# A decoder layer's MLP: second product with the Gelu's output as the stationary operand

## The chip, the cores and the metric

One core of one Trainium2 chip. The metric is the device time of one execution in microseconds, here the median of three runs. All tensors of the part that is looked at are fp32.

## The reference, cut to what matters

The layer is latent attention, self-attention, cross-attention, an MLP with a layer norm behind it, and a mixture of 16 experts, for 64 batches of 128 tokens of width 128. The change lies in the MLP (width 512 inside) and its bias:

```python
h = jax.nn.gelu(x @ ffW1 + ffb1, approximate=False)   # [64,128,512]
ff = h @ ffW2 + ffb2                                  # [64,128,128]
x = layer_norm(x + ff, g3, b3)
# then: out = residual + x, a layer norm of that, and router logits = normed @ router_w.T
```

## The kernel before

Everything stays in SBUF: X (the residual) and Y (the MLP's input and residual) hold all 64 batches, tokens on the partitions. Each engine has its own instruction stream; they meet only in semaphores. A `Signal` f["name"] counts how often a thing was done, and `at(n)` is the count after n times.

The MLP runs over 16 quads (QW = 4 batches, so 512 rows), in software-pipelined steps s. `runs(d)` asks whether quad s+d exists. `mlp_steps` unrolls the first and last steps, `mlp_loop` runs steps 4 to 13 as a loop with two steps in its body, p being 0 or 1. In step s, in this order:

- TensorE (`mlp_pe_step`): transposes of the rows of quad s+1 into B0, the first half of PB (L973); transposes back of quad s-1's output into B3 (L979); the first product, four chunks of 128 hidden units by 512 rows into SS (L986), with the transposes of the normed rows t2 of quad s-3 into B1f, the second half of PB (L992), after the second chunk; the router's logits of quad s-3 into B0 (L1001); the second product (L1008), w_f2 stationary and the Gelu's output moving, so that the output has its 128 features on the partitions and the quad's 512 rows along the bank B2.
- ScalarE (`mlp_act_step`): copy of the transposed rows to yT (L1016); four Gelus with the bias b_f1 (L1021), behind the second the copies of the transposed t2 to tT and T (L1027, L1028); the output from B2 with the bias b_f2, a value per partition, to oT (L1033).
- VectorE (`mlp_dve_step`): for quad s-1 the sum of B3 and Y into rb (L1039), mean and variance (L1044, L1049); for quad s-2 the same of X (L1055, L1061); then norm and gain of quad s-1 (L1066, L1070), t2 of quad s-2 (L1078), the shift (L1083), the logits with their bias for quad s-3 (L1087), and the sum into X (L1093).
- GpSimd (`mlp_pool_step`): the two inverse deviations (L951, L953) for quads s-1 and s-2, and a copy of the rows of quad s+2 to yb (L964), from which TensorE transposes.

The order within each engine is written out by hand. Steps -2 to 0 lie between the last steps of the pairs' stage before (`pair_steps`; its lines here are L582 to L594 on TensorE, L706 on ScalarE, L780 and L832 on VectorE, L884 to L896 on GpSimd). Steps 16 to 18 lie between the first steps of the expert stage, whose gates VectorE computes in `gate_stages` (L1133 and following). L370 and L462 belong to the first stage, the latent attention. All weights are loaded by SP's queue at the start.

Of the kernel before, what the change touches and what calls it, by code (L numbers as in the profile page):

```python
# [11 lines left out]
ALU = mybir.AluOpType  # L12
ACT = mybir.ActivationFunctionType
# [3 lines left out]
B, S, D = 64, 128, 128  # L17
# [6 lines left out]
QW = 4  # L24
NQ = B // QW
# [32 lines left out]
def apart(eng):  # L58

    eng.nop(nofuse=True)  # L60


def decoder_kernel(nc, a, out):
    ctx = ExitStack()
    with ctx:
        def sb(name, shape, dt=F32):
            return ctx.enter_context(nc.sbuf_tensor(name, shape, dt))
# [9 lines left out]
        Y = sb("Y", [128, B, D])  # L77
# [3 lines left out]
        id32 = sb("id32", [128, 128])  # L81
# [22 lines left out]
        w_f1 = sb("w_f1", [128, FF])  # L104
        w_f2 = sb("w_f2", [128, FF // 128, D])
        b_f1 = sb("b_f1", [128, FF // 128])
        b_f2 = sb("b_f2", [128, 1])
        gb = sb("gb", [128, 6, D])
        w_rt = sb("w_rt", [E, D])
        w_r = sb("w_r", [128, E])  # L110
        b_r = sb("b_r", [128, E])
# [797 lines left out]
        def pair_loop(eng, step, cross):  # L909
            first = NP * cross + 4  # L910
            with eng.Fori(0, (NP - 8) // 4) as t:
                for p4 in range(4):
                    step(eng, p4, lambda d: cross, *(4 * t + (first + p4 + d) for d in AHEAD), None)

        fn = ["y", "yT_ps", "yT", "h_ps", "h", "o_ps", "o", "b_ps", "r", "st", "ag", "ve", "rs", "n", "g",
              "f", "x2", "st2", "ag2", "ve2", "rs2", "n2", "t_ps", "t", "l_ps", "l"]
        f = {n: Signal(sem(f"mlp_{n}")) for n in fn}
        Vf = V[:].rearrange("p a c r -> p (a c r)")
# [13 lines left out]
        ve4b = sb("ve4b", [128, QW])  # L932
        rs4b = sb("rs4b", [128, QW])
        NHC = FF // 128

        tT = QKT[:].rearrange("r a b t g k -> r (a b t g k)").bitcast(F32)[:, 0:2 * QW * 128].rearrange(
            "r (a n) -> r a n", a=2)
# [18 lines left out]
        def mlp_pool_step(po, s, p, runs):  # L956
# [4 lines left out]
            if runs(2):  # L961
                po.wait_ge(f["yT_ps"].sem, f["yT_ps"].at(s + 1))
                apart(po)
                po.tensor_copy(yb[:, p], Y[:, bass.ds(QW * (s + 2), QW), :]).then_inc(f["y"].sem, 1)  # L964

        def mlp_pe_step(pe, s, p, runs):
            q = 1 - p
            if runs(1):
                pe.wait_ge(f["y"].sem, f["y"].at(s + 2))
                pe.wait_ge(f["l"].sem, f["l"].at(s - 3))  # L970
                pe.wait_ge(f["yT"].sem, f["yT"].at(s + 1))
                for b in range(QW):
                    mm = pe.transpose(B0[:, b * 128:(b + 1) * 128], yb[:, q, b, :], id32[:])  # L973
                mm.then_inc(f["yT_ps"].sem, 1)
            if runs(-1):
                pe.wait_ge(f["o"].sem, f["o"].at(s))
                pe.wait_ge(f["r"].sem, f["r"].at(s - 1))
                for b in range(QW):
                    mm = pe.transpose(B3[:, b * 128:(b + 1) * 128], oT[:, q, b * 128:(b + 1) * 128], id32[:])  # L979
                mm.then_inc(f["b_ps"].sem, 1)  # L980
            for c in range(NHC):
                if runs(0):
                    if c == 0:
                        pe.wait_ge(f["yT"].sem, f["yT"].at(s + 1))
                    pe.wait_ge(f["h"].sem, f["h"].at(NHC * s - NHC + c + 1))
                    pe.matmul(SS[:, c].rearrange("p g q -> p (g q)"), w_f1[:, c * 128:(c + 1) * 128],  # L986
                              yT[:, p, :], start=True, stop=True).then_inc(f["h_ps"].sem, 1)
                if runs(-3) and c == 1:
                    pe.wait_ge(f["n2"].sem, f["n2"].at(s - 2))
                    pe.wait_ge(f["t"].sem, f["t"].at(s - 3))  # L990
                    for b in range(QW):
                        mm = pe.transpose(B1f[:, b * 128:(b + 1) * 128], t2[:, b, :], id32[:])  # L992
                    mm.then_inc(f["t_ps"].sem, 1)
            if runs(-3):
                pe.wait_ge(f["t"].sem, f["t"].at(s - 2))
                if runs(1):
                    pe.wait_ge(f["yT"].sem, f["yT"].at(s + 2))
                else:
                    pe.wait_ge(f["l"].sem, f["l"].at(s - 3))
                for b in range(QW):  # L1000
                    mm = pe.matmul(B0[:, b * E:(b + 1) * E], tT[:, p, b * 128:(b + 1) * 128], w_r[:],  # L1001
                                   start=True, stop=True)
                mm.then_inc(f["l_ps"].sem, 1)
            if runs(0):
                pe.wait_ge(f["o"].sem, f["o"].at(s))
                for c in range(NHC):
                    pe.wait_ge(f["h"].sem, f["h"].at(NHC * s + c + 1))
                    mm = pe.matmul(B2[:], w_f2[:, c, :], hT[:, p, c, :], start=(c == 0), stop=(c == NHC - 1))  # L1008
                mm.then_inc(f["o_ps"].sem, 1)

        def mlp_act_step(act, s, p, runs):
            q = 1 - p
            if runs(1):
                act.wait_ge(f["yT_ps"].sem, f["yT_ps"].at(s + 2))
                act.wait_ge(f["h_ps"].sem, f["h_ps"].at(NHC * s))
                act.activation(yT[:, q, :], B0[:], ACT.Copy).then_inc(f["yT"].sem, 1)  # L1016
            for c in range(NHC):
                if runs(0):
                    act.wait_ge(f["h_ps"].sem, f["h_ps"].at(NHC * s + c + 1))
                    act.wait_ge(f["o_ps"].sem, f["o_ps"].at(s - 1))  # L1020
                    act.activation(hT[:, p, c, :], SS[:, c].rearrange("p g q -> p (g q)"), ACT.Gelu,  # L1021
                                   bias=b_f1[:, c:c + 1]).then_inc(f["h"].sem, 1)
                if runs(-3) and c == 1:

                    act.wait_ge(f["t_ps"].sem, f["t_ps"].at(s - 2))
                    act.wait_ge(f["l_ps"].sem, f["l_ps"].at(s - 4))
                    act.activation(tT[:, p, :], B1f, ACT.Copy)  # L1027
                    act.activation(T[:, bass.ds(QW * (s - 3), QW), :], B1f.rearrange("p (b t) -> p b t", b=QW),  # L1028
                                   ACT.Copy).then_inc(f["t"].sem, 1)
            if runs(0):  # L1030
                act.wait_ge(f["o_ps"].sem, f["o_ps"].at(s + 1))
                act.wait_ge(f["b_ps"].sem, f["b_ps"].at(s - 1))
                act.activation(oT[:, p, :], B2[:], ACT.Identity, bias=b_f2[:, 0:1]).then_inc(f["o"].sem, 1)  # L1033

        def mlp_dve_step(v, s, p, runs, beside=None):
            i = s - 1
            if runs(-1):
                v.wait_ge(f["b_ps"].sem, f["b_ps"].at(s))
                v.tensor_tensor(rb[:], B3[:].rearrange("t (b d) -> t b d", b=QW), Y[:, bass.ds(QW * i, QW), :],  # L1039
                                ALU.add).then_inc(f["r"].sem, 1)  # L1040
                v.wait_ge(f["r"].sem, f["r"].at(s))
                apart(v)
# [335 lines left out]
        def _(pe):  # L1378
# [53 lines left out]
            mlp_steps(pe, mlp_pe_step, 14, NQ + 1)  # L1432

            pe.wait_ge(f["h"].sem, f["h"].at(NHC * NQ))
            pe.wait_ge(f["o"].sem, f["o"].at(NQ))
            pe.wait_ge(f["r"].sem, f["r"].at(NQ))
            moe_pe(pe, -1, 1)
            mlp_steps(pe, mlp_pe_step, NQ + 1, NQ + 3)
# [112 lines left out]
        def _(sp):  # L1551
# [13 lines left out]
            for k, name in enumerate(("q1W", "w1W", "q2W", "w2W")):  # L1565
# [4 lines left out]
            sp.dma_start(w_f2[:], a["L0_xattn_ffW2"].rearrange("(c p) n -> p c n", p=128)).then_inc(s_w2, 16)  # L1570
            sp.dma_start(b_f1[:], a["L0_xattn_ffb1"].rearrange("(c p) -> p c", p=128),
                         allow_slow_non_contiguous=True).then_inc(s_w2, 16)
            sp.dma_start(b_f2[:], a["L0_xattn_ffb2"].rearrange("(p o) -> p o", o=1)).then_inc(s_w2, 16)
            for k, name in enumerate(("g1", "b1", "g2", "b2", "g3", "b3")):
                sp.dma_start(gb[:, k, :], a["L0_xattn_" + name].partition_broadcast(128)).then_inc(s_w2, 16)
            sp.dma_start(b_r[:], a["L0_ffn_router_b"].partition_broadcast(128)).then_inc(s_w2, 16)
            sp.dma_start(w_e[:], a["L0_ffn_expert_w"].rearrange("e h n -> h e n")).then_inc(s_w2, 16)
# [53 lines left out]
```

## Time and profile before

| | us |
|---|---|
| median of 3 runs | 1346.57 (1345.94 to 1346.78) |
| the profiled execution | 1344.5 |
| its span, first to last instruction | 1342.3 |
| busy over the span: TensorE (PE) | 1214.7 (90%) |
| VectorE (DVE) | 1163.6 (87%) |
| ScalarE (ACT) | 982.1 (73%) |
| GpSimd (POOL) | 809.1 (60%) |
| MLP stage | about 948 to 1117 |
| mean granted clock of TensorE | 0.986 of full |

A row of the profile names line, engine, operation, output and inputs, shapes and count, then busy time and the mean of one, then the idle time before it and what ended it. PEld is the loading of weights, which overlaps PE. In names of tiles the numbers are left out (B is B2 or B3, PB holds B0 and B1f, P0 is P, V is the buffer that yb, yT and oT share). A share of busy time is an average over stages with different limits.

### The profile page before, as it was taken

Reading aid. Unit: us, or ns where it says so; the run is one execution under the profiler, and the core shown is the slowest. Engines: PE = TensorE matmul, PEld = TensorE weight load, DVE = VectorE, ACT = ScalarE, POOL = GpSimd, SP = SyncE. Lnnn points to the kernel's source line nnn. Section 1 sums busy time; section 2 is a strip of 40 time slices with the busy share of each in tenths; the row PEclk is TensorE's granted clock in tenths of the full one; section 3 lists DMA queues with packets and bytes.
Section 4 is the critical chain, followed back from the end, with each engine's and each line's share of the span. In section 5 each row is a group of like instructions: output and inputs, shape, how many; then the busy total and the mean of one; then the engine's idle time right before and its main releaser. Section 6 shows DMA issues by size and latency. Waiting matters only on the chain.

```text
span 1342.3 us, 51133 instructions
## 1 busy us (share of the span) xinstructions
PE 1214.7 (90%) x19272; PEld 821.7 (61%) x19272; DVE 1163.6 (87%) x2999; ACT 982.1 (73%) x1912; POOL 809.1 (60%) x1258
## 2 busy tenths in 40 slices
PE   6898988987899999999999999998899998999998
PEld 3666666655677777777777777777455544444443
DVE  5999999987899999998888888886488788999998
ACT  4888888875788888888888888887444445666665
POOL 7888898882366666664444434445434335777776
PEclk9999999998999999999999999998999998999999
DMA  7200000000000000000000000000000000000000
GB/s 180 65 3 2 3 3 3 3 3 2 3 3 3 3 2 3 2 3 14 18 14 18 14 18 14 16 11 3 1 1 0 0 0 9 21 20 19 21 20 22
DMA packets 26107, 18.92 MB, mean 14 GB/s; under 512 B 3904, under 2 KB 23344, under 8 KB 25904
## 3 DMA queue, kind: packets, MB, share of 16 engines
q1 hardware_dynamic: 25024, 15.83, 4.3%
q8 instruction: 153, 2.51, 0.8%
q14 instruction: 50, 0.41, 0.1%
q10 hardware_dynamic: 880, 0.17, 0.1%
HBM read 11.80 MB, written 4.19 MB: 12 GB/s over the span
## 4 chain that ended last, share of the span: by engine, by line
PE 41%; POOL 26%; issue 16%; DVE 10%; ACT 5%; POOLq 1%; DVEq 1%; DMA 0%; ACTq 0%; SPq 0%
PE SS L1199 4%; PE PB L1205 4%; PE B L1008 4%; PE B L1199 4%; PE SS L986 4%; PE SS L1205 4%; POOL rstd L467 3%; DVE negm L747 3%; POOL Y L457 3%; POOL veps L465 3%; PE PB L582 2%; ACT QKT L735 2%; POOL xn L470 2%; PE B L563 2%; POOL r L892 2%
## 5 line engine op out<-in xcount | busy, mean ns | idle before, releaser
L747 DVE TENSOR_REDUCE negm<-SS 128x8 bf16<-128x1024 f32 (+1 forms) x256 | 302.2, 1181 | 37.1 <-PE SS L520 35.3
L884 POOL TENSOR_TENSOR r<-r,mvc 128x256 f32<-128x256 f32 x64 | 39.3, 614 | 217.4 <-DVE mvc L832 217.4
L528 PE MATMUL SS<-mT,sel 32*128 32x128 bf16 (+1 forms) x2048 | 151.4, 223 | 0.2
L532 PE MATMUL SS<-QKT 32*128 32x128 f16 (+1 forms) x2048 | 144.2, 216 | 0.3 <-issue 0.3
L520 PE MATMUL SS<-QKT 32*128 32x128 f16 (+1 forms) x2048 | 100.7, 214 | 18.2 <-DVE negm L747 10.5
L1240 POOL TENSOR_TENSOR P<-P 128x512 f32<-128x512 f32 x64 | 81.1, 1268 | 50.5 <-ACT P L1225 50.5
L532 PEld LDWEIGHTS SS<-QKT 32*128 32x128 f16 (+1 forms) x2048 | 110.6, 112 | 0.6 <-issue 0.5
L528 PEld LDWEIGHTS SS<-mT,sel 32*128 32x128 bf16 (+1 forms) x2048 | 106.8, 111 | 1.7 <-issue 1.1
L520 PEld LDWEIGHTS SS<-QKT 32*128 32x128 f16 x2048 | 71.7, 92 | 45.9 <-DVE negm L747 30.9
L1225 ACT ACTIVATE P<-B,gate 128x128 f32<-128x128 f32 x256 | 69.7, 385 | 34.7 <-PE B L1199 34.7
L1225 ACT ACTIVATE P<-SS,gate 128x128 f32<-128x128 f32 x256 | 69.6, 382 | 23.2 <-PE SS L1199 22.8
L370 DVE SCALAR_TENSOR_TENSOR P<-P,causal 128x1024 f32<-128x1024 f32 x64 | 85.9, 1362 | 0.0
L370 DVE SCALAR_TENSOR_TENSOR T<-T,causal 128x1024 f32<-128x1024 f32 x64 | 85.6, 1358 | 0.0
L664 ACT ACTIVATE T<-SS,maskbias 120x1024 f32<-120x1024 f32 x64 | 71.6, 1118 | 18.5 <-PE SS L532 16.4
L664 ACT ACTIVATE P<-SS,maskbias 120x1024 f32<-120x1024 f32 x64 | 71.6, 1118 | 15.7 <-PE SS L532 13.6
L667 ACT ACTIVATE P<-SS 128x1024 f32<-128x1024 f32 x64 | 65.9, 1029 | 14.0 <-PE SS L532 14.0
L667 ACT ACTIVATE T<-SS 128x1024 f32<-128x1024 f32 x64 | 65.9, 1029 | 10.9 <-PE SS L532 10.9
L551 PE MATMUL B<-P,V 128*32 128x128 f32 (+1 forms) x2048 | 71.0, 280 | 0.0
L551 PE MATMUL B<-T,V 128*32 128x128 f32 (+1 forms) x2048 | 69.5, 276 | 0.6 <-ACT OT L673 0.5
L1199 PE MATMUL SS<-w_e,P 128*128 128x512 f32 x128 | 63.8, 623 | 1.9 <-DVE L L1087 1.9
L735 ACT ACTIVATE QKT<-PB 128x1024 f16<-128x1024 f16 x64 | 65.1, 1017 | 0.4 <-PE PB L638 0.4
L780 DVE TENSOR_TENSOR r<-B,Y 128x256 f32<-128x256 f32 x64 | 27.1, 424 | 42.9 <-PE B L594 42.6
(218 smaller groups left out, 3850.7 us busy)
## 6 DMA issues: line engine op xcount, KB each, us to landing
out_dram<-O SPq DMA_DIRECT2D x64, 64.0 KB, 1.5
cx<-in_ctx SPq DMA_DIRECT2D x32, 120.0 KB, 2.2
mask_rows<-in_mask_Bx1xS2x_bk SPq DMA_DIRECT2D x1, 960.0 KB, 12.7
X<-in_x SPq DMA_DIRECT2D x2, 256.0 KB, 3.2
w_f<-in_L_xattn_ffW SPq DMA_DIRECT2D x2, 256.0 KB, 3.2
gb<-in_L_xattn_g SPq DMA_DIRECT2D x3, 64.0 KB, 4.8
gb<-in_L_xattn_b SPq DMA_DIRECT2D x3, 64.0 KB, 5.3
id<-in_c_ident SPq DMA_DIRECT2D x1, 64.0 KB, 2.0
```

Of the source, the lines that this page charges most:

```text
L370: v.scalar_tensor_tensor(z, z, P_LO, causal[:].unsqueeze(1).broadcast_to([128, 2 * NG, 128]), ALU.max, ALU.min).then_inc(m["clip"].sem, 1)
L520: mm = pe.matmul(SS[:, j % 2, h, 0:nk], QKT[r, 1 - p, b, 0, h, :], QKT[r, 1 - p, b, 1, h, 0:nk], start=not cross(1), stop=(not cross(1) or ...
L528: pe.matmul(SS[0:nkt, 2 + j % 2, h, :], sel[r, NG * bt + h, 0:nkt], mT[r, :], start=True, stop=False)
L532: mm = pe.matmul(SS[0:nkt, 2 + j % 2, h, :], QKT[r, p, bt, 1, h, 0:nkt], QKT[r, p, bt, 0, h, :], start=False, stop=True)
L551: mm = pe.matmul(B2[32 * c:32 * c + 32, b * 256 + g2 * 128:b * 256 + (g2 + 1) * 128], V[0:nk, (p4 + 3) % 4, 8 * b + 4 * g2 + c, 16 * i:16 ...
L664: act.activation(o, src, ACT.Exp, bias=maskbias[:, bass.ds(2 * (s - NP) + b, 1)], scale=SCALE_X).then_inc(pa["exp"].sem, 1)
L667: act.activation(o, src, ACT.Exp, scale=SCALE_X).then_inc(pa["exp"].sem, 1)
L735: act.activation(QKT[:, p, 1].rearrange("r t g k -> r (t g k)"), B0h.rearrange("r t g k -> r (t g k)"), ACT.Copy).then_inc(pa["qkB"].sem, 1)
L747: v.tensor_reduce(negm[:, 2 * u:2 * u + 2, NG * b:NG * b + NG], SS[:, 0:2, :, 0:nk], AX, ALU.max, negate=True).then_inc(pa["max"].sem, 1)
L1199: pe.matmul(bank(m % 2, c), tb[:, m // QW % 2, m % QW, :], w_e[:, 4 * c:4 * c + 4, :].rearrange("p e n -> p (e n)"), start=True, stop=True ...
L1205: pe.matmul(bank(n % 2, c), tb[:, n // QW % 2, n % QW, :], w_e[:, 4 * c:4 * c + 4, :].rearrange("p e n -> p (e n)"), start=True, stop=True ...
L1225: ins = act.activation(sc[:, m % 2, x, :], bank(m % 2, ex // 4)[:, ex % 4 * D:(ex % 4 + 1) * D], ACT.Copy, scale=gate[:, m // QW % 3, m % ...
```

## The change

The second product is turned round: the Gelu's output hT, 128 rows at a time, is the stationary operand and w_f2 the moving one, so each matmul has 128 columns and the output has the rows on the partitions. The four chunks of a batch are accumulated one after the other, batch by batch, into out2[p], which is B2 or B3 in turn. The transposes back, ScalarE's copy with the bias and their semaphores go. The bias comes as a row, repeated on all partitions (gb's seventh), and GpSimd adds it to Y in place, after it has copied the quad's rows to yb. VectorE adds out2 and Y. The transposes of the next quad's rows stand behind the logits, into B1f, from step 1 on; before that (`early`) they are where they were.

```diff
-        b_f2 = sb("b_f2", [128, 1])
-        gb = sb("gb", [128, 6, D])
+        gb = sb("gb", [128, 7, D])
...
+        out2 = (B2[:], B3[:])
...
 def mlp_pool_step(po, s, p, runs):
                 po.tensor_copy(yb[:, p], Y[:, bass.ds(QW * (s + 2), QW), :]).then_inc(f["y"].sem, 1)
+                po.wait_ge(f["y"].sem, f["y"].at(s + 3))
+                apart(po)
+                ys = Y[:, bass.ds(QW * (s + 2), QW), :]
+                po.tensor_tensor(ys, ys, gb[:, 6:7, :].broadcast_to([128, QW, D]), ALU.add).then_inc(f["base"].sem, 1)
...
 def mlp_pe_step(pe, s, p, runs):
-            if runs(1):
+            early = isinstance(s, int) and s < 1
+            def rows():
                 pe.wait_ge(f["y"].sem, f["y"].at(s + 2))
-                pe.wait_ge(f["l"].sem, f["l"].at(s - 3))
                 pe.wait_ge(f["yT"].sem, f["yT"].at(s + 1))
+                if runs(-3):
+                    pe.wait_ge(f["t"].sem, f["t"].at(s - 2))
                 for b in range(QW):
-                    mm = pe.transpose(B0[:, b * 128:(b + 1) * 128], yb[:, q, b, :], id32[:])
+                    mm = pe.transpose((B0 if early else B1f)[:, b * 128:(b + 1) * 128], yb[:, q, b, :], id32[:])
                 mm.then_inc(f["yT_ps"].sem, 1)
-            if runs(-1):
-                pe.wait_ge(f["o"].sem, f["o"].at(s))
-                pe.wait_ge(f["r"].sem, f["r"].at(s - 1))
-                for b in range(QW):
-                    mm = pe.transpose(B3[:, b * 128:(b + 1) * 128], oT[:, q, b * 128:(b + 1) * 128], id32[:])
-                mm.then_inc(f["b_ps"].sem, 1)
+            if runs(1) and early:
+                rows()
...
             if runs(-3):
                 pe.wait_ge(f["t"].sem, f["t"].at(s - 2))
-                if runs(1):
-                    pe.wait_ge(f["yT"].sem, f["yT"].at(s + 2))
-                else:
-                    pe.wait_ge(f["l"].sem, f["l"].at(s - 3))
+                pe.wait_ge(f["l"].sem, f["l"].at(s - 3))
                 (the logits, as before)
+            if runs(1) and not early:
+                rows()
             if runs(0):
-                pe.wait_ge(f["o"].sem, f["o"].at(s))
-                for c in range(NHC):
-                    pe.wait_ge(f["h"].sem, f["h"].at(NHC * s + c + 1))
-                    mm = pe.matmul(B2[:], w_f2[:, c, :], hT[:, p, c, :], start=(c == 0), stop=(c == NHC - 1))
+                pe.wait_ge(f["r"].sem, f["r"].at(s - 1))
+                for b in range(QW):
+                    for c in range(NHC):
+                        if b == 0:
+                            pe.wait_ge(f["h"].sem, f["h"].at(NHC * s + c + 1))
+                        mm = pe.matmul(out2[p][:, b * 128:(b + 1) * 128], hT[:, p, c, b * 128:(b + 1) * 128],
+                                       w_f2[:, c, :], start=(c == 0), stop=(c == NHC - 1))
                 mm.then_inc(f["o_ps"].sem, 1)
...
 def mlp_act_step(act, s, p, runs):
 (the copy to yT from B0 or B1f, behind the Gelus from step 1 on)
-            if runs(0):
-                act.wait_ge(f["o_ps"].sem, f["o_ps"].at(s + 1))
-                act.wait_ge(f["b_ps"].sem, f["b_ps"].at(s - 1))
-                act.activation(oT[:, p, :], B2[:], ACT.Identity, bias=b_f2[:, 0:1]).then_inc(f["o"].sem, 1)
+            if runs(1) and not early:
+                rows()
...
 def mlp_dve_step(v, s, p, runs, beside=None):
-                v.wait_ge(f["b_ps"].sem, f["b_ps"].at(s))
-                v.tensor_tensor(rb[:], B3[:].rearrange("t (b d) -> t b d", b=QW), Y[:, bass.ds(QW * i, QW), :],
+                v.wait_ge(f["o_ps"].sem, f["o_ps"].at(s))
+                v.wait_ge(f["base"].sem, f["base"].at(s))
+                v.tensor_tensor(rb[:], out2[1 - p].rearrange("t (b d) -> t b d", b=QW), Y[:, bass.ds(QW * i, QW), :],
...
-            sp.dma_start(b_f2[:], a["L0_xattn_ffb2"].rearrange("(p o) -> p o", o=1)).then_inc(s_w2, 16)
-            for k, name in enumerate(("g1", "b1", "g2", "b2", "g3", "b3")):
+            for k, name in enumerate(("g1", "b1", "g2", "b2", "g3", "b3", "ffb2")):
```

## Rows read from the trace of the kernel before

**Rows 1.** Windows view, MLP loop: busy PE, PEld, DVE, ACT, POOL; clock

```profile
1020.00:1040.00 20.00, 19.24 (x75) 10.51 (x74) 16.03 (x61) 9.41 (x16) 7.13 (x11) 1.00 0.00 0
```

**Rows 2.** Chain of waits, one loop step: start us, length us, work

```profile
1031.93 0.70 ACT V L1033
1032.67 0.66 PE B L979 x4
1033.33 1.72 PE SS L986 x4
1035.05 0.44 PE PB L992 x4
...
1037.20 0.80 PE PB L1001 x8
1038.00 3.54 PE B L1008 x8
1041.57 0.70 ACT V L1033
```

**Rows 3.** Timeline of TensorE, pairs' stage: start us, length us, instruction

```profile
709.94 0.39 PE L586 MATMUL PB<-w_x,cxT 128*128 128x128 f32 x2
710.17 0.61 PE L594 MATMUL B<-w_o,XO 128*128 128x128 f32 x4
```

**Rows 4.** Groups of instructions (lines view): busy us, mean ns of one, idle before

```profile
L1008 PEld LDWEIGHTS B<-P,w_f 128*128 128x128 f32 x128 | 23.3, 190 | 24.4 <-issue 24.2 <-ACT P L1021 0.2
```

**Rows 5.** Timeline of one loop step, VectorE and GpSimd

```profile
1033.49 0.69 DVE L1039 TENSOR_TENSOR rb<-B,Y 128x512 f32<-128x512 f32 x1 [1.34 <-PE B L979]
...
1038.34 0.69 DVE L1070 TENSOR_TENSOR rb<-nb,gb 128x512 f32<-128x512 f32 x1
...
1038.43 1.07 POOL L964 COPY V<-Y 128x512 f32 x1
...
1038.95 1.40 DVE L1078 TENSOR_SCALAR t<-X,mv8b,rs4b 128x128 f32 x4
...
1041.07 0.69 DVE L1093 TENSOR_TENSOR X<-X,nb 128x512 f32 x1
```

**Rows 6.** The same timeline, narrowed until one instruction of L1078 is left

```profile
1038.95 0.63 DVE L1078 TENSOR_SCALAR t<-X,mv8b,rs4b 128x128 f32 x1
```

**Rows 7.** One line's instructions (source view): count, ns least/median/most

```profile
L964 POOL COPY V<-Y x16: 610/864/1077, 933.2 to 1077.1; 128x512 f32 x10, 128x512 f32<-128x512 f32 x6
...
L1078 DVE TENSOR_SCALAR t<-X,mv8b,rs4b x64: 332/336/634, 973.2 to 1113.4; 128x128 f32 x40, 128x128 f32<-128x128 f32 x24
```

**Rows 8.** Timeline of the latent-attention stage, VectorE and GpSimd

```profile
99.88 1.21 DVE L370 SCALAR_TENSOR_TENSOR P<-P,causal 128x1024 f32<-128x1024 f32 x1
...
106.34 0.62 POOL L462 TENSOR_TENSOR xn<-X,mv 128x256 f32<-128x256 f32 x1
106.50 1.53 DVE L370 SCALAR_TENSOR_TENSOR P<-P,causal 128x1024 f32<-128x1024 f32 x1
```

**Rows 9.** GpSimd's sums of 128x512 over the whole span (lines view)

```profile
L1240 POOL TENSOR_TENSOR P<-P 128x512 f32<-128x512 f32 x64 | 81.1, 1268 | 50.5 <-ACT P L1225 50.5
```

**Rows 10.** Timeline around the MLP's first steps

```profile
948.96 0.61 POOL L884 TENSOR_TENSOR r<-r,mvc 128x256 f32<-128x256 f32 x1 [0.67 <-DVE mvc L832]
...
950.30 2.42 ACT L1021 ACTIVATE P<-SS,b_f 128x512 f32<-128x512 f32 x4
...
951.63 3.60 PE L1008 MATMUL B<-P,w_f 128*128 128x512 f32 x8
...
955.85 0.38 ACT L706 ACTIVATE XO<-PB 128x256 f32<-128x256 f32 x1
```

**Rows 11.** VectorE's timeline: L1039 of steps 2, 3 and 15

```profile
967.70 0.68 DVE L1039 TENSOR_TENSOR rb<-B,Y 128x512 f32<-128x512 f32 x1
...
975.80 0.68 DVE L1039 TENSOR_TENSOR rb<-B,Y 128x512 f32<-128x512 f32 x1
...
1091.32 0.69 DVE L1039 TENSOR_TENSOR rb<-B,Y 128x512 f32<-128x512 f32 x1 [1.43 <-PE B L979]
```

More of the change, by code:

```diff
@@ L913, in pair_loop @@
                     step(eng, p4, lambda d: cross, *(4 * t + (first + p4 + d) for d in AHEAD), None)
-        fn = ["y", "yT_ps", "yT", "h_ps", "h", "o_ps", "o", "b_ps", "r", "st", "ag", "ve", "rs", "n", "g",
+        fn = ["y", "yT_ps", "yT", "h_ps", "h", "o_ps", "base", "r", "st", "ag", "ve", "rs", "n", "g",
               "f", "x2", "st2", "ag2", "ve2", "rs2", "n2", "t_ps", "t", "l_ps", "l"]
@@ L1012, in mlp_act_step, with rows @@
             q = 1 - p
-            if runs(1):
+            early = isinstance(s, int) and s < 1
+            def rows():
                 act.wait_ge(f["yT_ps"].sem, f["yT_ps"].at(s + 2))
                 act.wait_ge(f["h_ps"].sem, f["h_ps"].at(NHC * s))
-                act.activation(yT[:, q, :], B0[:], ACT.Copy).then_inc(f["yT"].sem, 1)
+                act.activation(yT[:, q, :], B0[:] if early else B1f, ACT.Copy).then_inc(f["yT"].sem, 1)
+            if runs(1) and early:
+                rows()
             for c in range(NHC):
@@ L1029, in mlp_act_step @@
                                    ACT.Copy).then_inc(f["t"].sem, 1)
-            if runs(0):
-                act.wait_ge(f["o_ps"].sem, f["o_ps"].at(s + 1))
-                act.wait_ge(f["b_ps"].sem, f["b_ps"].at(s - 1))
-                act.activation(oT[:, p, :], B2[:], ACT.Identity, bias=b_f2[:, 0:1]).then_inc(f["o"].sem, 1)
+            if runs(1) and not early:
+                rows()
         def mlp_dve_step(v, s, p, runs, beside=None):
@@ L1434, in _ @@
             pe.wait_ge(f["h"].sem, f["h"].at(NHC * NQ))
-            pe.wait_ge(f["o"].sem, f["o"].at(NQ))
             pe.wait_ge(f["r"].sem, f["r"].at(NQ))
```

## The prediction

> **What bounds the kernel now.** I looked first at the page's busy slices for the MLP stage (948 to 1117 us); the diff touches nothing else but loads. The windows view of its loop [rows 1] shows TensorE busy 19.24 of 20 us, VectorE 16.03, ScalarE 9.41, GpSimd 7.13, at the full granted clock (1.00, the 2.4 GHz level). Then the chain of waits [rows 2] shows what one step (four batches) is made of: from the start of L979 at 1032.67 to the end of L1008 at 1041.54 TensorE works without a hole, 8.87 us; but ahead of L979 it waits for ScalarE's L1033 (0.70 us), which takes L1008's output. The start of L1039, VectorE's first instruction of a step, gives the period: 975.80 in step 3, 1091.32 in step 15 [rows 11], 115.52 / 12 = 9.63 us. VectorE is second: from L1039 at 1033.49 to the end of L1093 at 1041.76 is 8.27 us, and before its L1039 it idled 1.34 us for L979 [rows 5]. In steps 2 and 3, where its input is there already, L1039 comes after 975.80 - 967.70 = 8.10 us [rows 11]. That is VectorE's own period; with L1087, which step 2 lacks, I take 8.12, and 8.18 in the loop (8.27 less 0.09, by which neighbours' records overlap: L1070 ends 1039.03, L1078 begins 1038.95). In the last steps VectorE has the first two groups' gates as well, and the chain runs through it. So what the MLP gains is how much earlier VectorE starts step 15.
>
> **TensorE.** Of the 9.63 us, 0.76 lie outside the 8.87: 0.44 for the transposes of rows, L973 (four of the form of L992, 0.44 [rows 2]), which stay in another place, and 0.32 of hole, which goes. L979 goes too, 0.66. L1008 was 8 instructions of 512 columns in 3.54 us. It becomes 16 matmuls of 128 columns, 32 instructions, as each fp32 matmul is two here. The nearest rows are L586 and L594, fp32, 128x128 weights against 128 columns, new weights each time: L586's two take 709.94 to 710.17, 0.115 each, L594's four are (0.61 - 0.28) / 3 = 0.11 apart [rows 3]. I take 0.112, the row of the same form: 32 x 0.112 = 3.58. Low end 3.42 (L1008 without the gap behind it, as L986 takes 1.72 for half the work); high end 0.190 an instruction, the length of one weight load of this line [rows 4], if none were hidden. The step: 9.63 - 0.32 - 0.66 + 0.04 = 8.69 us.
>
> The Trainium skill speaks against this split (TensorE: Matmul & The Clock Gate, "Back-to-back issue gap"): sustained pairs of weight load and matmul come every 81 ns at 128 columns but every 131 ns at 512. As an estimate, by that ratio (4 x 81 / 131 = 2.5) the product would grow from 3.42 to 8.5 us and the change would lose some 47 us. Rows 2 and 3 give 4 x 0.112 / 0.43 = 1.04, and I go by them.
>
> The moved transposes go to the second half of PB, behind L1001. They wait for ScalarE's copies of the transposed t2 (L1001 waited for them too) and for a GpSimd copy made a step earlier, so they stall nowhere; queued behind them is the product alone. ScalarE's yT copy (L1016) then lies beside the 3.58 us product, and ScalarE loses L1033: about 4 us of work in a step, no bound. The product now wants all four Gelus in its first 0.9 us instead of one per 0.43 us. In the loop the transposes between give them the time. In step 0 they don't: the four Gelus end at 952.72 behind their table load, the product starts at 951.63 [rows 10] and wants the fourth 3 x 0.22 later, so it waits 0.5 us and ends 0.6 later in all. But L706, at 955.85 [rows 10], then stood behind L1033, which is gone: the last pair of the stage before comes about 0.3 us later. That is the one cost before the loop.
>
> The swapped load (a 64 KB row in place of a column) lies in the first slices beside others and is awaited in the middle of the first stage: nothing, and SP's count of loads is the same. The waits on f["o"] go with L1033. The product's new wait, r(s-1), is met: two banks alternate, and VectorE read that one a step before. VectorE's L1039 waits for the product itself now, without L1033 and L979 between, and for a GpSimd sum made three steps earlier.
>
> **GpSimd, and what it does to VectorE.** Added: one sum of 128x512 fp32 in place, once per quad. By itself it costs 1.27 us (L1240, the same form with other operands [rows 9]). GpSimd has room: 7.13 of 20 us. The sums of steps -2, -1 and 0 fall into the pairs' tail, whose last pairs come to GpSimd with idle time before them; the least of it is 0.67 us, before L884 at 948.96 [rows 10], and what that delays nobody waits for. But in the loop the sum stands right behind L964, and there the rows show a conflict. L964 is issued at 1038.43, while VectorE's L1070 (two operands in SBUF) runs to 1039.03, and takes 1.07 us [rows 5] where 0.61 is its least [rows 7]. VectorE's first L1078 then takes 0.63 us [rows 6] instead of 0.34 [rows 7] and ends at 1039.58, 0.08 behind the copy. The same in the first stage: L370 (two operands in SBUF) takes 1.21 us, but 1.53 when GpSimd's L462 is running at its issue, and ends 1.07 us after L462 has [rows 8]. So a streaming GpSimd instruction and such a VectorE instruction exclude each other, one whole instruction after the other.
>
> The sum will be issued at about 1039.6, in the middle of L1078's four, and gets in behind the one that runs. The next L1078 would have ended 0.35 after the sum's issue and now ends 1.27 + 0.08 after it. VectorE loses 1.0 us a step; L1083 and L1093 want the same access, so nothing fills it. Bounds: 0, if the two were interleaved; 1.36, if GpSimd kept hold from the copy on into the sum (the first L1078 would end 1.35 later, at 1040.94). I take 1.0, as both sides of rows 5 and 6 changed over at an instruction's end.
>
> The Trainium skill has a rule behind this (GPSIMD Engine Reference, "Key points"): GpSimd shares its SBUF interfaces with VectorE and contends with instructions in a two-port mode or with two SBUF inputs. The trace agrees, by the 0.29 and 0.32 us above.
>
> **The sum.** VectorE's period becomes 8.18 + 1.0 = 9.18 us, longer than TensorE's 8.69, shorter than 9.63: the bound moves to VectorE, and TensorE waits at L992 for t2. Starts of L1039: step 2 at 967.70 + 0.3 + 1.0 = 969.0; step 3, + 8.10 + 1.0, 978.1; step 4, + 8.12 + 1.0, 987.2; ten loop steps of 9.18, so step 14 at 1079.0; step 14 has no sum, + 8.12: step 15 at 1087.1. Before: 1091.32 [rows 11]. Gain 4.2 us. Behind it VectorE's work is the same, and the MoE stage shifts as a whole. The profiled execution took 1344.5 us (span 1342.3 and 2.2 around it), so it would be 1340.3; the median of the runs shown lies 2.07 higher, at 1346.57, and I forecast 1346.57 - 4.2 = 1342.4.
>
> **Rivals.**
> A, the forecast: 60%. Its own range is 1339 to 1346 (a loss of 0.75 to 1.25 us in each of 13 steps moves it by 3.3 either way).
> B, TensorE stays the bound, because the sum costs VectorE under 0.3 us. For: L1070 itself ran its usual 0.69 us while L964 waited, so GpSimd may be the one to give way more often. Against: rows 6 and 8. Step 3 of TensorE would begin at some 972.8 and wait 0.4 us for t2; 973.2 + 12 x 8.69 = 1077.5, L1039 of step 15 at 1077.6. Gain 13.7, time 1332.9. 17%, with what lies between.
> C, GpSimd keeps hold through copy and sum: VectorE loses 1.36, gain 4.2 - 13 x 0.36 = -0.5, time 1347.1: no change. Against: the first L1078 ended as the copy did. 10%.
> D, slower: weight loads aren't hidden behind 128 columns. At 0.190 each [rows 4] the product is 6.08 us and the step 8.69 - 3.58 + 6.08 = 11.19; 12 x 1.56 = 19 us more, 1366. It decides from (9.63 - 5.11) / 32 = 0.141 us an instruction on. Against: rows 3. 5%.
> The other 8% is unnamed: 4 slower, 3 faster, 1 neither.
>
> **Numbers.** Predicted 1342.4. The range goes from B's end to C's: 1332.5 to 1346.8. A change under 0.2% (2.7 us) can't be told from none here. Faster: 50 of A's 60 (a loss below 1.12 us), B's 17, 3 of the rest: 0.70. Within: 10 of A, 10 of C, 1: 0.21. Slower: D and 4: 0.09.
>
> **What would show it.** In the loop's windows, VectorE without a gap before L1039, a period of 9.2 us, and TensorE below its 19.24 per 20 us, waiting for t2 at L992; GpSimd's new line at 1.3 us or more; one of L1078's four at about 1.3 us; the product's instructions every 0.11 us. It is wrong if L1039 still waits for TensorE (B), if two of L1078 or L1083 too are held up (C), or if the product's weight loads open gaps in TensorE (D).

## The result, and the profile after

The changed kernel takes 1339.32 us (median of 6 runs, 1337.28 to 1342.43); the kernel before, run beside it, 1346.26 (6 runs, 1344.79 to 1347.18). The ratio is 0.995, 95% interval 0.9939 to 0.9961: 6.9 us less, between 5.2 and 8.2. Forecast were 1342.4 and a gain of 4.2, range 1332.5 to 1346.8. The profiled execution took 1337.28 us, its span 1335.5.

Lines have moved: L1053 is what L1039 was, L1092 what L1078 was, L1097 L1083, L1107 L1093, L993 L986, L999 L992, L1005 L1001, L1017 the product (L1008), L983 the transposes of rows, L969 GpSimd's new sum; in the stage before, L779 is L780.

The windows view, after, answers to [rows 1] (same columns):

```profile
1020.00:1040.00 20.00, 19.27 (x120) 14.08 (x119) 18.80 (x63) 9.85 (x17) 9.77 (x13) 1.00 0.00 0
```

VectorE went from 16.03 to 18.80 of 20 us, GpSimd from 7.13 to 9.77; TensorE's 19.27 hides that its weight loads now wait. The waits view of 1000 to 1070 us (what waited for what: us in total, times, longest) says so:

```profile
PEld PB L999 <- DVE t L1092: 4.2, 4, 1.1
PE PB L999 <- DVE t L1092: 1.9, 8, 0.3
```

One loop step, after, from the timeline of all engines. It answers to [rows 5] and [rows 2]:

```profile
1031.14 0.68 DVE L1053 TENSOR_TENSOR rb<-B,Y 128x512 f32<-128x512 f32 x1
...
1033.35 3.74 PE L1017 MATMUL B<-w_f,P 128*128 128x128 f32 x32
...
1035.97 0.69 DVE L1084 TENSOR_TENSOR rb<-nb,gb 128x512 f32<-128x512 f32 x1
1036.06 1.07 POOL L964 COPY V<-Y 128x512 f32 x1
1036.58 2.35 DVE L1092 TENSOR_SCALAR t<-X,mv8b,rs4b 128x128 f32 x4
...
1037.28 1.30 POOL L969 TENSOR_TENSOR Y<-Y,gb 128x512 f32 x1 [0.16 <-POOL V L964]
...
1038.85 0.68 DVE L1097 TENSOR_TENSOR nb<-rb,gb 128x512 f32<-128x512 f32 x1
1039.06 0.66 PE L999 MATMUL PB<-id,t 128*128 128x128 f32 x4 [0.25 <-DVE t L1092]
...
1039.65 0.69 DVE L1107 TENSOR_TENSOR X<-X,nb 128x512 f32 x1
1040.36 0.69 DVE L1053 TENSOR_TENSOR rb<-B,Y 128x512 f32<-128x512 f32 x1
```

L1053 has no idle time in front of it any more, and the next one follows after 9.22 us. The four of L1092 take 2.35 us where they took 1.40, with the sum in the middle. One of the four carries all of it, as its line in the source view says (ns least/median/most), which answers to [rows 7]:

```profile
L1092 DVE TENSOR_SCALAR t<-X,mv8b,rs4b x64: 331/337/1290, 972.6 to 1106.6; 128x128 f32 x40, 128x128 f32<-128x128 f32 x24
```

VectorE's timeline, L1053 of steps 2, 3, 4, 8, 14, 15 and 16 after; the first of them and step 3 and 15 answer to [rows 11]:

```profile
967.14 0.68 DVE L1053 TENSOR_TENSOR rb<-B,Y 128x512 f32<-128x512 f32 x1
976.18 0.68 DVE L1053 TENSOR_TENSOR rb<-B,Y 128x512 f32<-128x512 f32 x1
985.22 0.68 DVE L1053 TENSOR_TENSOR rb<-B,Y 128x512 f32<-128x512 f32 x1
...
1022.00 0.69 DVE L1053 TENSOR_TENSOR rb<-B,Y 128x512 f32<-128x512 f32 x1
...
1077.00 0.68 DVE L1053 TENSOR_TENSOR rb<-B,Y 128x512 f32<-128x512 f32 x1
1084.80 0.68 DVE L1053 TENSOR_TENSOR rb<-B,Y 128x512 f32<-128x512 f32 x1
1094.19 0.68 DVE L1053 TENSOR_TENSOR rb<-B,Y 128x512 f32<-128x512 f32 x1
```

Steps 2 to 4 are 9.04 apart, step 4 to 14 is 91.78, so 9.18 a step; step 14 to 15 is 7.80.

**Where the 6.9 us come from.** Part of it lies ahead of the MLP, where nothing was changed but GpSimd's tail. The last pair's start on VectorE, before:

```profile
946.64 0.36 DVE L756 RECIPROCAL rden<-B 128x32 f32<-128x32 f32 x1 [3.04 <-PE B L570]
...
957.12 0.42 DVE L780 TENSOR_TENSOR r<-B,Y 128x256 f32<-128x256 f32 x1 [8.24 <-PE B L594]
```

and after:

```profile
944.78 0.36 DVE L755 RECIPROCAL rden<-B 128x32 f32<-128x32 f32 x1 [3.04 <-PE B L569]
...
955.62 0.42 DVE L779 TENSOR_TENSOR r<-B,Y 128x256 f32<-128x256 f32 x1 [8.61 <-PE B L593]
```

The changed kernel is 1.86 us early at 944.78, and then loses the forecast 0.3 or so (8.61 us idle instead of 8.24). About half of this lead goes with TensorE's granted clock: the lead grows from 0.95 us to 1.91 between 929.8 and 932.1 us, where the clock was 0.50, the 1.2 GHz level, in the profile before and still 1.00 in the one after. The other half was there at 863 us already, and I have no cause for it. In the repeat of the changed kernel (e4) the same start fell at 959.61, later than before the change, so the lead doesn't belong to the change. A measure that leaves it out is the time from this start to the end of the span: 1342.3 - 957.12 = 385.2 us before, 1335.5 - 955.62 = 379.9 after, 380.5 in e4. So behind the last pair the change brought 5.3 and 4.7 us, less the 0.37 ahead of it. I call this time the tail, and use it for every kernel below.

The tail has a part in which all versions do the same work, from the start of step 16 to the end. It takes 240.6 to 241.9 us over all twelve profiles, and 241.3 and 241.9 in the two of the changed kernel. So a tail is good to about 0.6 us. The time from the last pair's start to step 16 repeats better: 138.57 us after and 138.63 in e4, 131.11 in e2 and 131.13 in e10. Before it is 143.84, so up to step 16 the change brings 5.2 or 5.3 us, and 4.8 or 4.9 with the 0.37 ahead of it taken off.

### The profile page after: what moved, and what is told of

The parts are those of the page before. It is cut to its first block, busy times and chain, and to the rows that moved or that the text cites. A ratio compares the mean times of both kernels' runs of the same rounds, so it can differ in the third digit from the quotient of the medians.

```text
span 1335.5 us, 51778 instructions
## 1 busy us (share of the span) xinstructions
PE 1205.4 (90%) x19592; PEld 845.0 (63%) x19592; DVE 1174.3 (88%) x2999; ACT 973.6 (73%) x1896; POOL 828.7 (62%) x1274
## 4 chain that ended last, share of the span: by engine, by line
PE 30%; POOL 29%; issue 19%; DVE 16%; ACT 4%; POOLq 1%; DVEq 1%; DMA 0%; ACTq 0%; SPq 0%
PE SS L1213 4%; PE PB L1219 4%; PE B L1213 4%; PE SS L1219 4%; POOL rstd L466 3%; DVE negm L746 3%; POOL Y L456 3%; POOL veps L464 3%; PE PB L581 2%; DVE t L1092 2%; ACT QKT L734 2%; PE B L562 2%; POOL xn L469 2%; POOL r L891 2%; POOL rstdc L844 2%
## 5 line engine op out<-in xcount | busy, mean ns | idle before, releaser
L1036 ACT ACTIVATE P<-SS,b_f 128x512 f32<-128x512 f32 x64 | 43.4, 688 | 58.6 <-PE SS L993 57.5
L666 ACT ACTIVATE P<-SS 128x1024 f32<-128x1024 f32 x64 | 65.9, 1029 | 13.7 <-PE SS L531 13.7
```

The costliest lines, as they stand in the source:

```text
L666: act.activation(o, src, ACT.Exp, scale=SCALE_X).then_inc(pa["exp"].sem, 1)
```

## The experiments

The theory: the step is now set by VectorE, and all of its loss against the possible is the collision of GpSimd's sum with L1092, one instruction's exclusion. Rivals: the sum costs by being there (GpSimd's queue), or the moved transposes or the product's new form cost or bring something too. Medians are set beside those of the kernel before in the same set: 1346.11 for e1 to e4, 1346.42 for e5 to e8, 1348.34 for e9 and e10.

**e1: no sum on GpSimd.** The bias is folded into gb[:, 3] once, and what b_f1 gets too much by it is taken out by four small products and four ScalarE instructions ahead of step 0.

```diff
-                po.tensor_tensor(ys, ys, gb[:, 6:7, :].broadcast_to([128, QW, D]), ALU.add).then_inc(f["base"].sem, 1)
...
+            v.tensor_tensor(gb[:, 3, :], gb[:, 3, :], gb[:, 6, :], ALU.add).then_inc(s_prep2, 1)
...
+            for c in range(NHC):
+                mm = pe.matmul(B0[:, c:c + 1], w_f1[:, c * 128:(c + 1) * 128], b_f2[:], start=True, stop=True)
...
+            for c in range(NHC):
+                act.activation(b_f1n[:, c:c + 1], B0[:, c:c + 1], ACT.Identity, bias=b_f1[:, c:c + 1],
+                               scale=-1.0).then_inc(s_hidn, 1)
```

> The bias is put into the cross-attention norm's shift once, and taken out of the hidden layer's bias once (four small products and four ScalarE instructions ahead of step 0), so GpSimd's sum is gone from every step. Theory 1 (the sum holds VectorE up 0.95 us a step, and VectorE is the bound): TensorE becomes the bound with 8.7 us a step, VectorE's L1092 goes back to 1.40 us, L1053 waits for the product; 8 to 9 us under the changed kernel, about 1331. Rival (the sum costs nothing, the stage is bound by something else in the new order): within 1.5 us of the changed kernel, period still 9.2 us.

1336.06 us (ratio 0.9919, 0.9905 to 0.9933). Its loop on VectorE's timeline:

```profile
1041.28 0.69 DVE L1051 TENSOR_TENSOR rb<-B,Y 128x512 f32<-128x512 f32 x1 [0.47 <-PE B L1016]
...
1046.74 1.40 DVE L1090 TENSOR_SCALAR t<-X,mv8b,rs4b 128x128 f32 x4
...
1049.99 0.69 DVE L1051 TENSOR_TENSOR rb<-B,Y 128x512 f32<-128x512 f32 x1 [0.44 <-PE B L1016]
```

Without the sum t2 takes 1.40 us again, VectorE waits for the product (L1016), and the step is 8.73 us: (1067.45 - 1032.53) / 4. The tail is 371.0, 14.2 under before. Of that the median shows 10, since the setup stands in front of the last pair: in this profile the pair began 12.6 us after the one before it, in e4 10.0. A part of these 2.6 us may be the granted clock, 0.83 in 950 to 960 us here and 1.00 in e4. The expectation had about 1331 and left the setup out.

**e2: the same sum, moved.** It adds quad s+1 at the head of GpSimd's step, behind a wait for VectorE's first result r(s), so that it runs beside the bn_stats.

```diff
         def mlp_pool_step(po, s, p, runs):
+            if runs(1):
+                po.wait_ge(f["y"].sem, f["y"].at(s + 2))
+                if not isinstance(s, int) or s >= 1:
+                    po.wait_ge(f["r"].sem, f["r"].at(s))
+                apart(po)
+                ys = Y[:, bass.ds(QW * (s + 1), QW), :]
+                po.tensor_tensor(ys, ys, gb[:, 6:7, :].broadcast_to([128, QW, D]), ALU.add).then_inc(f["base"].sem, 1)
... (the sum behind the copy goes)
```

> [...] Theory 1 (what costs is the collision of the sum with L1092 and L1097, not the sum): the sum takes 1.27 to 1.3 us, VectorE's bn_stats keep their 0.87 us for four, L1092 1.40; period 8.7 us, 8 to 9 us under the changed kernel. Rival A (GpSimd's sum slows any VectorE instruction beside it): bn_stats longer, about as the changed kernel. Rival B (GpSimd gets late with the inverse deviation, since the sum ends just as mean and variance are there): VectorE waits at L1080 for 0.3 to 0.8 us more, 4 to 8 us under the changed kernel.

1331.92 us (ratio 0.9901, 0.9887 to 0.9916), the tail 371.75, 13.4 under before. A step of its loop:

```profile
1036.03 0.69 DVE L1056 TENSOR_TENSOR rb<-B,Y 128x512 f32<-128x512 f32 x1 [0.47 <-PE B L1020]
1036.82 0.88 DVE L1061 BATCH_NORM_STATS2 st<-rb 128x6 f32<-128x128 f32 x4
1036.97 1.28 POOL L963 TENSOR_TENSOR Y<-Y,gb 128x512 f32 x1 [3.68 <-DVE rb L1056]
...
1041.17 0.87 POOL L971 COPY V<-Y 128x512 f32 x1
1041.48 1.40 DVE L1095 TENSOR_SCALAR t<-X,mv8b,rs4b 128x128 f32 x4
```

The sum takes its 1.28 us, the bn_stats beside it the 0.88 that they take anywhere (0.87 after), and the step is 8.73 us. So in the loop neither the sum's time on GpSimd nor its traffic costs anything; its place did. Once it does cost: in step 1 GpSimd is late anyway, and the sum stands in front of the inverse deviation that VectorE waits for:

```profile
963.25 1.27 POOL L963 TENSOR_TENSOR Y<-Y,gb 128x512 f32<-128x512 f32 x1 [0.17 <-POOL Y L895]
...
965.86 1.38 DVE L1083 TENSOR_SCALAR nb<-rb,mv,rs 128x128 f32<-128x128 f32 x4 [4.83 <-POOL rs L953]
```

From step 1 to 2 e2 takes 10.45 us and e1, without a sum, 9.24. These 1.2 us are all that lies between the two up to step 16 (131.11 against 129.91 us). The expectation's rival B had this wait, but in every step. This is the fastest version that computes the reference.

**e3: the sum twice** (bias added twice), one behind the other.

```diff
+                po.wait_ge(f["base"].sem, f["base"].at(2 * s + 5))
+                apart(po)
+                po.tensor_tensor(ys, ys, gb[:, 6:7, :].broadcast_to([128, QW, D]), ALU.add).then_inc(f["base"].sem, 1)
```

> Every GpSimd sum is done twice, so the bias is added twice. Theory 1 (VectorE is the bound and each sum excludes it for its own length): 1.1 to 1.3 us more in each of 13 steps, period 10.3 to 10.5 us, 14 to 17 us over the changed kernel, about 1355. Rival (TensorE or its waits are the bound and VectorE has room): under 3 us more.

1353.78 us (ratio 1.0057, 1.0043 to 1.0072), 7.7 slower than before and 13.3 over the changed kernel in the same set (e4), a little under the 14 expected. The second sum is L972:

```profile
1037.08 2.36 DVE L1095 TENSOR_SCALAR t<-X,mv8b,rs4b 128x128 f32 x4
...
1037.79 1.31 POOL L969 TENSOR_TENSOR Y<-Y,gb 128x512 f32 x1 [0.16 <-POOL V L964]
1039.26 1.31 POOL L972 TENSOR_TENSOR Y<-Y,gb 128x512 f32 x1 [0.16 <-POOL Y L969]
1039.36 1.75 DVE L1100 TENSOR_TENSOR nb<-rb,gb 128x512 f32<-128x512 f32 x1
```

L1100 (two operands in SBUF) takes 1.75 us instead of 0.68 and ends 0.54 behind the sum: it was started 0.10 after it and ran only when it had ended. The step is 10.28 us, 1.1 more than after. Each sum beside such work costs one exclusion of about a microsecond.

**e4: the changed kernel again**, unedited.

> The changed kernel again, to tell what lies in the MLP stage from what moves with TensorE's granted clock ahead of it. If the 1.8 us by which the first profile is earlier before the MLP begins belong to the change, the point where the last pair's sum starts (L779) is again near 955.6; if they are chance, it moves by a microsecond or two between profiles while the distance from there to the expert stage stays. The gain inside the stage should stay 4.9 us and the median gain lie between 5 and 7 us.

1340.47 us (ratio 0.9951, 0.9938 to 0.9964), tail 380.5. The last pair started at 959.61 instead of 955.62, so the first profile's lead was chance. Up to step 16 the gain is 5.2 us again.

**e5: the moved transposes alone put back** at the head of every step (`early = True`, with the waits that they had before).

```diff
-            early = isinstance(s, int) and s < 1
+            early = True
             def rows():
                 pe.wait_ge(f["y"].sem, f["y"].at(s + 2))
+                pe.wait_ge(f["l"].sem, f["l"].at(s - 3))
                 pe.wait_ge(f["yT"].sem, f["yT"].at(s + 1))
-                if runs(-3):
-                    pe.wait_ge(f["t"].sem, f["t"].at(s - 2))
... (the logits wait for the copy to yT again, and ScalarE's copy moves with the transposes)
```

> The changed kernel with one part undone: the transposes of the next quad's rows and their copy by ScalarE stand at the head of every step again, in B0. Theory 1 (VectorE is the bound at 9.2 us a step and TensorE has 0.5 us to spare): nothing moves, within 1.5 us of the changed kernel, period 9.2 us. Rival (the gain comes from having the rows a step ahead, since at the head they wait for L1101's logits and hold the first product up): 3 to 8 us over the changed kernel.

1341.91 us (ratio 0.996, 0.9944 to 0.9975), tail 381.65: 1.2 to 1.8 more than e4 and after, and 1.8 more up to step 16 (140.43 us). From step 5 to 14 the loop is VectorE's as in the changed kernel (9.19 us a step). The difference lies at steps 5 and 15, where L1055 waits for the product, 1.19 and 0.62 us; in the changed kernel it waits at neither:

```profile
988.81 0.65 PE L982 MATMUL PB<-id,V 128*128 128x128 f32 x4 [2.66 <-DVE L L1103]
...
999.64 0.69 DVE L1055 TENSOR_TENSOR rb<-B,Y 128x512 f32<-128x512 f32 x1 [1.19 <-PE B L1019]
...
1090.85 0.69 DVE L1055 TENSOR_TENSOR rb<-B,Y 128x512 f32<-128x512 f32 x1 [0.62 <-PE B L1019]
```

The first of the two begins in step 4: at the head the transposes of rows (L982) wait 2.66 us for VectorE's logits sum, and the product of that step comes late. So the theory's "nothing moves" misses: it holds in the steady loop, not in the first steps and at the end.

**e6: e5 and e2 together.**

> The same undone in e2, where TensorE is the bound at 8.73 us a step. If the place of the transposes matters only by the waits in front of them: they need VectorE's L1101 of the step before, which now ends about 0.9 us before the step begins, so nothing is held up: within 1.5 us of e2, about 1332. Rival: the wait for the logits comes late in some steps, VectorE and TensorE then wait for each other in turn, 0.2 to 0.5 us a step, 3 to 6 us over e2.

1336.98 us (ratio 0.992, 0.9903 to 0.9937), tail 375.3 against e2's 371.75; the theory's "within 1.5 us" misses. Here too the place of the transposes matters, though hardly in the steady loop (8.78 against 8.73 us): from step 1 to 15 e6 takes 1085.09 - 962.02 = 123.07 us and e2 1079.54 - 958.89 = 120.65. The 2.4 are lost in TensorE's first steps (L985 is the transposes of rows):

```profile
969.60 0.66 PE L985 MATMUL PB<-id,V 128*128 128x128 f32 x4 [0.40 <-POOL V L971]
...
978.55 0.66 PE L985 MATMUL PB<-id,V 128*128 128x128 f32 x4 [0.92 <-POOL V L971]
...
988.30 0.65 PE L985 MATMUL PB<-id,V 128*128 128x128 f32 x4 [0.76 <-DVE L L1106]
```

At the head they wait for GpSimd's copy and for VectorE's logits sum, 2.08 us in three steps; behind the logits they find both done. In e2 TensorE keeps that lead, so that VectorE runs at its own 8.1 to 8.3 us until step 8 and waits for the product only from step 9 on; in e6 it waits from step 5 on. The other 1.1 of the tail lie behind step 16, in the part that differs by as much between profiles anyway, so they aren't laid to the transposes.

**e7: the kernel before with the sum added** behind the copy (bias added twice).

```diff
                 po.tensor_copy(yb[:, p], Y[:, bass.ds(QW * (s + 2), QW), :]).then_inc(f["y"].sem, 1)
+                po.wait_ge(f["y"].sem, f["y"].at(s + 3))
+                apart(po)
+                ys = Y[:, bass.ds(QW * (s + 2), QW), :]
+                po.tensor_tensor(ys, ys, gb[:, 6:7, :].broadcast_to([128, QW, D]), ALU.add).then_inc(f["base"].sem, 1)
... (the bias loaded as gb's seventh row, and the wait for the sum in mlp_dve_step)
```

> The kernel before, with GpSimd's sum added in the same place behind L964 (so the bias is added twice). Theory 1: VectorE idles 1.34 us a step there, the collision takes 0.95 of it: L1078 at 2.35 us, period still 9.6 to 9.7, within 1.5 us of the kernel before. Rival (the sum costs by delaying t2, rs or the copy that TensorE's head waits for): 3 to 10 us over the kernel before.

1351.08 us (ratio 1.0035, 1.0021 to 1.0049): 4.7 slower, against the theory's nothing; up to step 16 6.2 us more than before (150.06 against 143.84). I had reckoned that VectorE's 1.34 us of idle [rows 5] would take the sum's 0.95. It didn't, and in the loop the timeline shows why:

```profile
1025.80 2.36 DVE L1083 TENSOR_SCALAR t<-X,mv8b,rs4b 128x128 f32 x4
...
1028.68 0.21 DVE L1092 TENSOR_TENSOR L<-PB,b_r 128x64 f32 x1
...
1029.02 0.65 PE L977 MATMUL PB<-id,V 128*128 128x128 f32 x4 [0.64 <-DVE L L1092]
```

The logits' sum L1092 (L1087 in the kernel before) stands behind t2 on VectorE, and TensorE's first transposes of the next step write B0, which this instruction must have read. Held up by 0.95, it comes after the product's end, so TensorE waits 0.64; the wait for ScalarE at the transposes back (L983, L979 before), some 0.4 us in the kernel before, is gone in return. The step is 9.90 us instead of 9.67 (before, in the same steps 7 to 13). The idle time was VectorE's, but this instruction had a slack of only 0.3 us (0.95 - 0.64).

That is 2.1 us from step 5 to 16. The other 4.1 are lost in steps 1 to 4. In steps 1 and 2 VectorE has no idle time ahead of its next step, before as after [rows 11], and loses the full 0.95 each. Steps 3 and 4 take 0.73 and 1.50 us more; the transposes at the head of step 4 wait 2.36 us for the logits' sum.

**e8: e2 with the product in its old form**, 8 instructions of 512 columns (its rows come out as columns, so the output is mixed up).

```diff
-                for b in range(QW):
-                    for c in range(NHC):
-                        if b == 0:
-                            pe.wait_ge(f["h"].sem, f["h"].at(NHC * s + c + 1))
-                        mm = pe.matmul(out2[p][:, b * 128:(b + 1) * 128], hT[:, p, c, b * 128:(b + 1) * 128],
-                                       w_f2[:, c, :], start=(c == 0), stop=(c == NHC - 1))
+                for c in range(NHC):
+                    pe.wait_ge(f["h"].sem, f["h"].at(NHC * s + c + 1))
+                    mm = pe.matmul(out2[p], w_f2[:, c, :], hT[:, p, c, :], start=(c == 0), stop=(c == NHC - 1))
```

> e2 with the second product as it was, 8 instructions of 512 columns with w_f2 stationary, whose output is left untransposed, so rows and features are mixed up. It prices the turning of the product alone where TensorE is the bound. By the spacings in the traces (32 x 0.112 against 8 x 0.427): 0.14 to 0.16 us less a step, 1.7 to 2.5 us under e2, about 1330. Rival (weight loads in front of 128 columns cost more than the spacing shows, at the borders of the product): 4 us or more under e2.

1332.5 us (ratio 0.9888, 0.987 to 0.9907), tail 371.15. Its steps take (1062.80 - 1045.62) / 2 = 8.59 us:

```profile
1045.62 0.69 DVE L1053 TENSOR_TENSOR rb<-B,Y 128x512 f32<-128x512 f32 x1 [0.31 <-PE B L1018]
1054.23 0.69 DVE L1053 TENSOR_TENSOR rb<-B,Y 128x512 f32<-128x512 f32 x1 [0.34 <-PE B L1018]
1062.80 0.69 DVE L1053 TENSOR_TENSOR rb<-B,Y 128x512 f32<-128x512 f32 x1 [0.30 <-PE B L1018]
```

So turning the product costs 0.14 us a step where TensorE is the bound (3.74 us for the product against 3.60 here). In step 0 it costs more: the last pair begins 9.29 us after the one before it, against 10.01 in e2. From that earlier pair to step 16 e8 is 1.95 us shorter than e2 (139.17 against 141.12), within the 1.7 to 2.5 expected; the whole times can't tell it from nothing.

**e9: e7 with the sum moved as in e2**, to test the reason given for e7.

> The kernel before, with GpSimd's sum added (so the bias goes in twice), but at the head of GpSimd's step, behind the wait for r(s), beside VectorE's bn_stats instead of beside its four t2 instructions. Theory (the 4.7 us that the sum cost the kernel before when it stood behind the copy came from the collision: L1083's four took 2.36 us, the logits' sum of VectorE ended later, and TensorE's transposes at the head of the next step wait for that sum): L1083 1.40 us again, no wait of L977 for VectorE in the loop, period 9.63, median 1345 to 1347.5. Rival (GpSimd's extra 1.3 us a step costs whatever it lies beside, by its queue or by SBUF): the period stays near 9.90 and the time near 1351.

1348.14 us (ratio 0.9993, 0.9978 to 1.0008): nothing lost by the whole time. The t2 instructions take 1.40 us, no L980 (the transposes of rows) waits for VectorE behind step 4, and the step is (1068.95 - 991.58) / 8 = 9.67 us, as in the same steps before, (1062.55 - 985.18) / 8 = 9.67:

```profile
1035.71 1.40 DVE L1086 TENSOR_SCALAR t<-X,mv8b,rs4b 128x128 f32 x4
...
1039.88 0.69 DVE L1047 TENSOR_TENSOR rb<-B,Y 128x512 f32<-128x512 f32 x1 [1.35 <-PE B L986]
1049.60 0.69 DVE L1047 TENSOR_TENSOR rb<-B,Y 128x512 f32<-128x512 f32 x1 [1.45 <-PE B L986]
```

The rival, that GpSimd's 1.3 us cost wherever they lie, falls for the loop. (The median lies above the range expected, but so does that of the kernel before in this set.) Up to step 16 e9 takes 0.8 us more than before, all of it in the first three steps: 1.2 in step 1, as in e2, of which step 3 gives 0.4 back.

**e10: e2 again**, unedited.

> The fastest correct version once more, unchanged (the kernel after with the sum beside the bn_stats). A repeat, to see how far one kernel moves between chips and executions: period 8.73 in the loop, from the last L779-like wait to the end of the span 371.8 within 0.6 us; the median 1331 to 1335, whatever the stages ahead of the MLP take.

1334.49 us (ratio 0.9898, 0.9874 to 0.9921), tail 1330.7 - 958.88 = 371.8, the step 8.73 us. With e2 that is a gain of about 14 us over the kernel before by the medians (14.2 and 13.9) and 13.4 by the tails, of which the change as given realises about five.

## Why the prediction was right, step by step

**The collision, 1.0 us.** Right in kind, place and size. One of L1092's four takes 1.29 us instead of 0.34; the sum, begun 0.7 after their first, takes 1.30, and L1092 loses 1.30 - 0.35 = 0.95. In step 1, which has no t2 yet, the sum meets L1080 instead, which takes 2.33 us where its like took 1.38 before: 0.95 again. In e1 and e2 L1092 takes its 1.40 us again, e3 adds a second collision at L1100, and e7 and e9 show the same in the other kernel. Rival C (GpSimd keeps hold from copy to sum) would have had 1.36: the gap of 0.16 between copy and sum lets one VectorE instruction in. The Trainium skill's rule (GPSIMD Engine Reference, "Key points": GpSimd contends with VectorE's instructions in a two-port mode or with two SBUF inputs) agrees with the trace at L1100, which has two SBUF inputs and loses 1.07 us. L1092 and L1080 have one tensor input, so the rule covers them only in a two-port mode, and no run shows the mode.

**The bound moves to VectorE, 9.18 us a step.** Right: 9.18 measured, no idle time before L1053, TensorE waiting for t2 at L999. Rival B's picture, TensorE as the bound, is what e1, e2 and e10 show once the sum is elsewhere: 8.73 us measured where B said 8.69. B had this from step 3 on, though, and in e2 it begins at step 9, so that e2's tail is shorter by 13.4 where B said 13.7 is partly luck: by the start of step 15, where B's 13.7 were reckoned, e2 has gained 11.85.

**The product.** 32 instructions every (3.74 - 0.275) / 31 = 0.112 us, as taken from [rows 3]; e8 puts the price at 0.14 us a step, where the working had 0.04 (3.58 - 3.54). It set the turned form, without the gap behind it, against the old one with its gap; 3.58 - 3.42 = 0.16 was the like for like. Rival D is out: the weight loads of 0.19 us are hidden. The Trainium skill's figures (TensorE: Matmul & The Clock Gate, "Back-to-back issue gap"), which as an estimate made this 47 us, are not borne out for these fp32 matmuls: four times the instructions took 3.74 us against 3.60, 1.04 times as long.

**Step 0, 0.3 us.** L779 came 0.37 late against the pair before it. Right, and in its two parts: e8, without the turned product, has it 0.36 early, which is what L1033's going gives (forecast 0.3), and the turned product costs 0.72 (forecast 0.6).

**The starts.** Less the 1.86 us of lead that the MLP stage found, the forecast is 967.14, 976.2, 985.3 and 1077.1 for steps 2, 3, 4 and 14; measured 967.14, 976.18, 985.22 and 1077.00.

**What was mis-sized.** Step 14 was to take 8.12 and took 7.80. I had taken away the new sum there, but not the copy L964 in front of it, which has no quad left to copy either: the same L1092 then takes 1.11 us and not 1.40. Another 0.25 came in step 15: a small instruction of the gates, L1138 before, took 0.67 us beside a GpSimd copy and takes 0.22 (L1152) now; the copy meets L1107 instead, which takes 0.96 us and not 0.68. With 0.1 in the loop these make up the difference between the 4.2 us forecast and the 4.9 that the change brings up to step 16. The first profile's lead of 1.86 us at 944.78 is no part of it; e4 lacks it. What the medians show above 4.9 (6.9, and 5.6 in e4) I can't lay to a part of the change. The range's upper end, called C's, is 1346.8, while C's own time is 1347.1; nothing hangs on it.

**The moved transposes** I costed at nothing. Where they stand now they stall nowhere, as forecast. But left at the head they would have cost this kernel 1.8 us up to step 16 (e5), and 2.4 us the kernel with the sum elsewhere (e6). The working gave no price for that and needed none for its sum, which is of the kernel with the transposes moved; but nobody could have read from it that this part of the change is worth having.

## What to carry to other kernels

Before moving work to an engine with idle time, look at which instructions of its neighbour will run beside it, not at how much: in the loop the same 1.3 us sum cost nothing beside bn_stats, and 8.5 us of this kernel (e4 against e2) where VectorE's t2 stood. Look also at what stands behind it on its own engine while that engine is late (e2's step 1). Idle time of an engine is slack only for the instruction right before it; those further ahead may release another engine earlier (e7). When an operand's transposes stand at the head of a step, they inherit the waits of the step before; behind other work they wait for nothing here. The price lies in the first steps and at the end, hardly in the steady loop, so a loop's period alone doesn't show it (e5, e6).

## What the runs showed of the hardware

- A GpSimd instruction of 128x512 fp32 and a VectorE instruction with two operands in SBUF, or of L1092's kind, run one after the other, at instructions' ends: 0.95 us lost on 1.30 (L1092) and on 1.31 (L1080 in step 1), 1.07 on 1.31 (L1100), nothing at bn_stats. GpSimd's own sum stretched only from 1.27 or 1.28 to 1.30.
- GpSimd's small instructions of 128x4 (L951, L953) run beside VectorE's L1080 without a visible price (1.11 us for its four, as L1092's four take in steps 14 and 15, where they meet nothing), and 0.16 us between two GpSimd instructions is enough for VectorE to get in.
- Granted clock in the tail of the pairs, much the same program up to there: 0.50 before, 0.83 after, 0.75 in e4, 0.66 in e2 (930 to 940 us). The last pair begins anywhere from 955.6 to 960.7 us in the profiles of the changed kernel and near copies of it (after, e2, e4, e5, e6, e8, e10). Not all of that arises there: e4 is 3.3 us behind the profile after at 863 to 866 us already, and its clock was lower in 300 to 350 us (0.78 against 0.90). The six whole times of the changed kernel spread over 5 us, while the tails agree within 0.1 us (e2, e10) and 0.6 us (after, e4).
